# W1 laid into the ring by pairs of rows, and x transposed by every second column

**Profiler page.** One profiled execution on the slowest core, in us unless ns is written; L12 is line 12 of the kernel. 1 busy time (PEld: TensorE's weight loads), 2 busy tenths in 40 slices (PEclk: granted clock), 3 DMA queues, 4 the chain that ended last, 5 costly groups with the idle time before them and its releaser, 6 DMA issues.

```text
span 1337.9 us, 27112 instructions
## 1 busy us (share of the span) xinstructions
PE 1165.6 (87%) x7476; PEld 884.9 (66%) x7477; DVE 771.8 (58%) x2228; ACT 532.7 (40%) x1015; POOL 416.4 (31%) x328
## 2 busy tenths in 40 slices
PE   5541999999948999999999999999988289999996
PEld 4540999999935445555455555555443289999996
DVE  7773444444434876767777776767841534444443
ACT  2110222222232275666656565566655022222221
POOL 4776444444441010030303021030202324444444
PEclk9999999999978699999999999999989689999998
DMA  7647999999946834453445445453203289998985
GB/s 252 225 144 269 236 229 224 232 224 221 236 81 122 163 50 111 80 134 64 121 66 126 90 86 128 80 132 51 58 17 142 96 233 226 233 228 223 233 221 112
DMA packets 140169, 207.44 MB, mean 155 GB/s; under 512 B 18496, under 2 KB 77888, under 8 KB 139584
## 3 DMA queue, kind: packets, MB, share of 16 engines
q1 hardware_dynamic: 106240, 159.61, 45.5%
q0 software_dynamic: 27456, 36.46, 14.5%
q10 hardware_dynamic: 6400, 10.51, 2.7%
HBM read 140.32 MB, written 68.06 MB: 156 GB/s over the span
## 4 chain that ended last, share of the span: by engine, by line
PE 69%; DVE 9%; issue 7%; POOL 5%; ACT 5%; DMA 4%; ACTq 1%; SPq 0%; POOLq 0%; DVEq 0%
PE ps L603 18%; PE ps L615 14%; PE ps L852 7%; PE ps L888 7%; PE ps L908 7%; PE ps L753 5%; POOL xs_lists L463 4%; DVE mx L877 3%; PE ps L954 2%; ACT probs L895 2%; PE ps L593 2%; PE ps L760 2%; PE ps L366 2%; DMA x_after_ffn<-attn,tidx 2%; ACT scratch L739 1%
## 5 line engine op out<-in xcount | busy, mean ns | idle before, releaser
L877 DVE TENSOR_REDUCE mx<-ps 128x1 f32<-128x512 f32 x512 | 332.9, 684 | 130.5 <-PE ps L852 128.7
L895 ACT ACTIVATE probs<-ps 128x512 f32<-128x512 f32 x512 | 293.1, 602 | 210.2 <-PE ps L888 202.7
L603 PE MATMUL ps<-xT,probs 128*128 128x128 f32 x2304 | 284.9, 277 | 0.0
L603 PEld LDWEIGHTS ps<-xT,probs 128*128 128x128 f32 x2304 | 272.9, 194 | 0.0
L852 PE MATMUL ps<-kst,qst 128*128 128x512 f32 x512 | 255.7, 513 | 8.4 <-DVE mx L877 6.0
L645 DVE SCALAR_TENSOR_TENSOR hidT_l<-ps,hidT_h 128x512 fp32r<-128x512 f32 x144 | 99.6, 692 | 231.6 <-ACT hidT_h L636 231.2
L888 PE MATMUL ps<-qst,kst 128*128 128x512 f32 x512 | 216.5, 426 | 8.4 <-ACT probs L895 6.6
L615 PE MATMUL ps<-w2h,hidT_h 128*128 x576 | 174.3, 303 | 0.1
L636 ACT ACTIVATE hidT_h<-ps 128x512 fp32r<-128x512 f32 x144 | 86.0, 598 | 210.0 <-PE ps L603 210.0
L334 POOL TENSOR_TENSOR rstd<-veps,mhalf 128x4 f32<-128x4 f32 x24 | 24.7, 1028 | 461.1 <-DVE veps L309 461.0
L615 PE MATMUL ps<-w2h,hidT_l 128*128 x576 | 162.8, 283 | 0.0
(11 more groups left out here) (154 smaller groups left out, 1210.7 us busy)
## 6 DMA issues: line engine op xcount, KB each, us to landing
probs<-in_L_ffn_W SPq DMA_DIRECT2D x144, 512.0 KB, 4.4
parts<-xs_lists SPq DMA_DIRECT2D x144, 130.0 KB, 3.7
qst<-qk_parts SPq DMA_DIRECT2D x96, 128.0 KB, 4.4
kst<-qk_parts SPq DMA_DIRECT2D x90, 128.0 KB, 5.6
qk_parts<-parts SPq DMA_DIRECT2D x28, 256.0 KB
qk_parts<-part SPq DMA_DIRECT2D x28, 256.0 KB
x<-in_L_attn_X SPq DMA_DIRECT2D x8, 512.0 KB, 4.2
scratch<-in_L_ffn_W ACTq DMA_DIRECT2D x8, 512.0 KB, 4.5
```

Source lines behind the costliest of these rows:

```text
L603: mm = nc.tensor.matmul(ps[:, 2 + w, j * P:(j + 1) * P], w1_ring[:, (u + 3) % 4, c, j * P:(j + 1) * P], xsT[:, w, c * P:(c + 1) * P], star ...
L877: nc.vector.tensor_reduce(mx[:, U % 2, col:col + 1], ps[:, max_bank(U, s), :], AXX, ALU.max).then_inc(s_red, 1)
L895: nc.scalar.activation(probs[:, (32 * U + s) % PSLOTS, :], ps[:, 4 + s % 2, :], ACT.Exp, scale=LOGIT_SCALE).then_inc(s_exp, 1)
```

**Starting point.**

| | us |
|---|---|
| median of 3 runs | 1345.89 |
| lowest, highest | 1340.74, 1346.37 |
| the profiled execution's own time | 1339.72 |
| its span in the profile | 1337.9 |
| PE busy in the span | 1165.6 (87%) |
| DVE, ACT, POOL busy | 771.8, 532.7, 416.4 |

**Reference program.**

```python
def _L0_ffn_ref(x, Wg, W1, W2):          # W1 [8, 256, 512], W2 [8, 512, 256]
    ...
    topw, topi = jax.lax.top_k(probs, TOP_K)       # TOP_K = 2
    ...
    h = jax.nn.relu(jnp.einsum('nd,edf->enf', xt, W1))
    y = jnp.einsum('enf,efd->end', h, W2)
    out = jnp.einsum('ne,end->nd', combine, y)
x = x + 0.5 * _L0_ffn_ref(_layernorm(x, axis=-1), L0_ffn_Wg, L0_ffn_W1, L0_ffn_W2)
x = x + _L0_attn_ref(_layernorm(x, axis=-1), L0_attn_W_qkv, L0_attn_b_qkv, L0_attn_W_out, L0_attn_b_out)
x = x + 0.5 * _L0_ffn_ref(_layernorm(x, axis=-1), L0_ffn_Wg, L0_ffn_W1, L0_ffn_W2)
```

**Modification.** W1's rows are regrouped: partition p of the ring now holds rows 2p and 2p + 1, which are adjacent in DRAM, as one piece of 4 KB. For the sum over the 256 input values to pair the same rows, transpose c takes the columns c, c + 2, c + 4, ... of x. The number of instructions, the bytes moved and the two products stay as they are.

```diff
-        w1_rows = w1.rearrange("e (c p) f -> e p c f", p=P)
+        w1_rows = w1.rearrange("e (p c) f -> e p c f", p=P)
...
-                        eng.dma_start(w1_ring[:, u], w1_rows[ds(e, 1)].rearrange("a p c f -> p (a c) f")
+                        eng.dma_start(w1_ring[:, u].rearrange("p c f -> p (c f)"), w1_rows[ds(e, 1)].rearrange("a p c f -> p (a c f)")
                                       ).then_inc(q.w1[u], 16)
...
                             mm = nc.tensor.transpose(ps[:, u % 2, c * P:(c + 1) * P],
-                                                     xs[:, u, c * P:(c + 1) * P], ident[:])
+                                                     xs[:, u, 0:D].rearrange("p (q c) -> p c q", c=DC)[:, c], ident[:])
```

**Effect.** Slower: a run takes 1.2% more time than it did.

The kernel became slower: 1358.7 us median (1357.67 to 1362.71, 6 runs) against 1342.88 us (1340.66 to 1346.37, 6 runs), a ratio of 1.0122 with a 95% interval of 1.0098 to 1.0145. The profiled execution took 1361.77 us, with a span of 1360.0 us.

A forecast was written before the change was run, and what follows sets the result against it. The prediction took TensorE to bound the tile loop of the two expert stages; 0 on TensorE and 0 to -2 us at the stages' ends gave 1344 us, within 1337 to 1351 us.

The forecast's parts named there:

- TensorE bounds the kernel in the expert stages: Tile loop of both expert stages: TensorE busy for the whole 50.00 us of both windows, at the full clock.
- the turn of 3.43 us: Tile loop of the expert stages: one turn every 3.43 us, 144 turns about 494 us, expected to stay so.
- PE never waits here: Expert-stage windows: PE never waits for a load, so DMA engines, busy 0.91 and 0.89, are close to their limit, not past.
- fewer, longer pieces lower the DMA share from 0.9 to perhaps 0.8: W1 loads: half as many pieces of twice the length lower the DMA share, but off the path, as PE has no idle time.
- the adds would lose a fraction of their time, 0 to 2 us in all,: Add near the end of each expert stage (3.49 us): less traffic beside it might shorten it; 0 to 2 us, both stages.
- the stride costs nothing: Transposes reading x at a stride of two values: no cost; their 0.22 us and the 3.43 us turn stay.
- The rival that I named: Transposes' strided weight loads at half speed: 0.22 us more in 144 turns, 32 us, about 1377 us; slower by over 0.5%: 0.11.

**Why the prediction was wrong.**

**The main cause.** The new W1 loads slow down the chain of indirect adds that puts the results into DRAM, and this chain stood at the limit already. With the new loads alone, the transposes as before, the kernel is 1.0071 times the kernel before (1.0046 to 1.0097), and TensorE's waits for the late low half of the hidden values are there as after the whole change; with the strided transposes alone it is 0.9997 times (0.9973 to 1.0021). When the adds were replaced by lighter plain writes on both sides, 1327.64 and 1329.59 us were measured: the change cost 0.15 to 0.2% in place of 1.2%. Each add waits until the second one before it has landed, and follows it by 1.4 us at the soonest; the first add of an expert waits until the one just before it has landed too. In the first stage the 40 adds of five experts of eight tiles took 139.45 us before the change and 147.20 us after it. TensorE's own turns need about 40 x 3.43 = 137.2 us and 40 x 3.47 = 138.8 us for them (an estimate from undisturbed turns). So the adds went at TensorE's pace with no room to spare, and then 6% slower. The lag grows from expert to expert, the four result buffers fill, VectorE waits for an add (104.5 us in the first stage, 21.8 us before), its next instruction (the low half of the hidden values) starts late, and TensorE waits for that: 6.7 us in the first stage before its second products, and 0.1 us before the change.

**That TensorE bounds the kernel in the expert stages** was right for the trace of before, and the turn of 3.43 us was read rightly. What was wrong was to take "PE never waits here" for "nothing else is near". The rows of waits showed GpSimd waiting for its own adds for 48.0 us in the first stage and 82.4 us in the second, and VectorE waiting for adds for 21.8 us in the first. They were a hint that the chain of adds had little room, with a DMA share of 0.9, but no measure of it: with plain writes in place of the adds, GpSimd's row read 155.1 us in the first stage, and TensorE lost nothing. The chain that ended last says more: in the first stage it passed through adds at 349.62, 356.03 and 361.12 us already before the change.

**That fewer, longer pieces lower the DMA share from 0.9 to perhaps 0.8** failed. SyncE's queue went from 45.5% to 44.6%. With the lighter adds, where both loads run at the same pace, the share was 0.77 to 0.79 with the old loads and 0.75 or 0.76 with the new ones in the windows from 240 to 360 us. The length of a piece bought 0.02. An engine was busy with a piece of 4 KB for a mean 208 ns and with one of 2 KB for 106 ns, so halving the number saved nearly nothing.

**That the adds would lose a fraction of their time, 0 to 2 us in all,** had the wrong sign. It is the step that failed: the kernel took 15.8 us more, and nearly all of that goes through the adds. With the pieces cut back to 2 KB, the rows, the output and all else as after the change, the kernel took 1348.97 us, 1.0058 times before (1.0037 to 1.0080), so the length of the pieces carries about half of the change (0.64 of 1.22 points). The landing of an add as such hardly moved: in the first stage the mean of all 72 from issue to landing is 5.0 us before, 5.2 us after, and 5.0 us with the 2 KB pieces. The adds that the first add of an expert waits for moved more: a mean of 5.1 us from issue to landing before, 5.9 us after, 5.5 us with the 4 KB pieces alone, and 5.0 to 5.3 us in all the runs with shorter pieces. These are 8 adds of one execution each, and the second stage doesn't show it, so why the chain slows down is less well shown than that it does. The Trainium skill, "DMA: Bandwidth & Descriptors", section on queues, rings and completion order, says that each DMA engine goes round between the queues a whole packet at a time, and that a packet is a number of descriptors. If one turn of the W1 queue carries as many pieces of 4 KB as of 2 KB, it holds the adds' queue up for longer; the 208 ns of a 4 KB piece and the landings above fit that, but no run here shows the order inside an engine, so that part is argued.

**That the stride costs nothing** was wrong in the trace and nearly harmless in the time. The weight load of a strided transpose takes 199 ns, not 141 ns, and a turn 3.46 or 3.47 us, not 3.43 us. The rival that I named, that the strided read halves the speed of these loads and costs 0.22 us a turn (1377 us in all), was five to seven times too large. The Trainium skill, "SBUF — State Buffer", in its note on cachelines, says that fp32 can be read free of charge up to a stride of 4 values; this trace disagrees for TensorE's weight load at a stride of 2, and the measurement decides. On top of the new loads the stride seems to weigh more: 1.0071 without and 1.0122 with it. In the first stage, with equal tiles, the parts nearly add up (8.1 us for the loads, 1.5 us for the stride, 10.7 us together); the rest of the distance is in the second stage, where the runs don't work on the same tiles.

**What stays open.** With pairs of neighbouring rows in 2 KB pieces and plain transposes the kernel took 1351.21 us, 1.0046 times before (1.0024 to 1.0067), where the gap in the ring that this needed took 1.0004 by itself. So the place of the rows in DRAM seems to have a price of its own, about 0.4%. Why is not known, and no run here tells it. Nor does any run tell why longer pieces on one queue slow down the adds on another, or whether it is the adds' many small packets, their reads or their share of the engines that makes them so sensitive.

**What to carry to other kernels.**

Before a transfer is made coarser, look at what else uses the DMA engines, and at the transfers whose landing a later step waits for: small, latency-bound ones can lose more than the large one gains. An engine at 100% is one limit, and a chain of waits that keeps just its pace (139.45 us for 40 tiles, where TensorE needs 137.2) is the next. Measure such a chain from issue to issue over many turns, so that its rare longer waits, here one per expert, are in it, and hold it against the pace of the busy engine. And a stall that needs a backlog shows only late in a stage, so compare windows along the stage, not one near its start.

**What the runs showed of the hardware.**

- Weight loads of 128x128 f32 with every second value took a median 199 to 210 ns against 141 ns contiguous, but TensorE's turn grew by only 0.03 to 0.04 us for two of them.
- W1 in pieces of 1, 2 and 4 KB, with the same rows and transposes, gave 1346.6, 1348.97 and 1358.7 us (ratios 1.0033, 1.0058, 1.0122 to the kernel before, timed beside each): in this mix of transfers the longest pieces were the slowest. An engine was busy for a mean 54, 106 and 208 ns with one piece, so the length changed the engines' load little.
- Indirect writes of the same 128 rows landed a median 3.2 us after issue in the first stage, and indirect adds 5.1 to 5.3 us over the runs. With the writes, which come in a third of the packets, the DMA share of a dense window fell from about 0.91 to 0.78, and the kernel gained 0.9%.
